# One-hots and part of the radial split kept in PSUM, and the last node tiles moved inside a branch, in a two-layer graph kernel

## What was changed

Bank 7 of PSUM, free in the first layer's loop, takes the plain one-hots of two blocks, a copy of the row 0..31 that they are compared with, a column of zeros for the split, and the split's `rest`. The second layer keeps its one-hots in SBUF. The work on the last two node tiles (`ending`) stands inside the branch of `in_order` (and again behind `late`), and so ahead of the skips over `is_far` and `late`; GpSimd begins the second layer's gathers once `y` is stored, and waits for `pre` ahead of block 3. The last tiles' buffers are moved out of the blocks that these gathers fill. In the last iteration TensorE does the node tile's `linear` ahead of the last block, and VectorE takes the last base from registers that are already loaded.

```diff
-        rad_in, rad_rest = carve(RN, RP), carve(RN, RP)
+        rad_in = carve(RN, RP)
...
-            used[0] = n * (4 * D + 10)
+            used[0] = 3 * K * D + n * (4 * D + 10)
...
+        plain0 = [banks[7][:, s * K * W:(s + 1) * K * W].rearrange("p (k n) -> p k n", k=K) for s in range(2)]
+        iota0 = banks[7][:, 2 * K * W:2 * K * W + W]
+        none0 = banks[7][0:RP, 2 * K * W + W:2 * K * W + W + 1].to_broadcast([RP, RN])
+        rad_rest = banks[7][0:RP, 512 - RN:512]
...
                 body(ITERS - 1, False, True, NE - 1)
+                ending()
             with engine.If(late):
...
-        def onehots(dve, dst, t):
+        def onehots(dve, dst, numbers, t):
-            return dve.tensor_tensor(dst[:, :, 0, :], iota[:].rearrange("p (o n) -> p o n", o=1).to_broadcast([P, K, W]),
+            return dve.tensor_tensor(dst, numbers.rearrange("p (o n) -> p o n", o=1).to_broadcast([P, K, W]),
                                      rel[:, bass.ds(t, K)].rearrange("p (k o) -> p k o", o=1).to_broadcast([P, K, W]), ALU.is_equal)
-        def scaled_onehots(dve, dst, t, built, c):
+        def scaled_onehots(dve, dst, plain, t, built, c):
             dve.wait_ge(built, c + 1)
-            return dve.tensor_tensor(dst[:, :, 1:5, :], dst[:, :, 0:1, :].to_broadcast([P, K, 4, W]), attr(t), ALU.mult)
+            return dve.tensor_tensor(dst[:, :, 1:5, :], plain.rearrange("p k (j n) -> p k j n", j=1).to_broadcast([P, K, 4, W]), attr(t), ALU.mult)
-        def split(dve, src, rest, parts, steps, m, n):
+        def split(dve, src, rest, parts, none, steps, m, n):
...
             if m == 0:
                 ins = dve.tensor_tensor(parts[:, 0, :], src, none, ALU.add)
             elif m == 1:
                 ins = dve.tensor_tensor(rest, src, parts[:, 0, :], ALU.subtract)
             elif m == 2:
+                none = zeros[0:src.shape[0], 0:1].to_broadcast(list(src.shape))
                 ins = dve.tensor_tensor(parts[:, 1, :], rest, none, ALU.add)
             else:
                 ins = dve.tensor_tensor(parts[:, 2, :], rest, parts[:, 1, :], ALU.subtract)
...
 # SyncE, first layer; the same on the other engines
-                found = iterations(sp, body)
+                def ending():
+                    for s in range(U):
+                        sp.wait_ge(gathered[0][s], (ITERS - (s >= LASTQ)) * 16 * K)
+                    for h in range(2):
+                        sp.dma_start(idx[h][:], a["src"][h]).then_inc(idx_loaded[1][h], 16)
+                    sp.wait_ge(rad_stored, 48 * ITERS)
+                    for q in range(U):
+                        load_radial(sp, rad[q], q, rad_loaded[q])
+                    for n, t in enumerate(LAST):
+                        nodes0.store(sp, t, n)
+                    nodes0.all_stored(sp, NT)
+                found = iterations(sp, body, ending)
...
 # GpSimd
                     for q in range(U):
+                        if table is y_dram and q == 3:
+                            nodes0.all_stored(pool, NT)
                         gather_block(pool, 0, q, True, table, loaded, landed, freed)
...
-                nodes0.all_stored(pool, NT)
+                pool.wait_ge(nodes0.y_stored, 16 * NT)
                 gather_all(y_dram, idx_loaded[1], gathered[1], summed[1])
...
 # TensorE, first layer's body and ending
+                        if tile is not None and last and q == LASTQ - 1:
+                            nodes0.linear(pe, tile)
                         pe.wait_ge(operands_ready, c + 1)
...
-                            if q == 4:
+                            if q == 4 and not last:
                                 nodes0.linear(pe, tile)
...
+                def ending():
+                    staggered(pe, nodes0.sums, nodes0.transposes, nodes0.linear)
...
 # VectorE, start and first layer's body
+                dve.memset(banks[7][:, 2 * K * W + W:2 * K * W + W + 1], 0.0)
+                dve.wait_ge(iotas_set, 1)
+                dve.tensor_copy(iota0, iota[:]).then_inc(iotas_set, 1)
...
-                        onehots(dve, hot[s], t).then_inc(onehot_built[0], 1)
-                        scaled_onehots(dve, hot[s], t, onehot_built[0], c).then_inc(operands_ready, 1)
+                        onehots(dve, plain0[s], iota0, t).then_inc(onehot_built[0], 1)
+                        scaled_onehots(dve, hot[s], plain0[s], t, onehot_built[0], c).then_inc(operands_ready, 1)
...
-                            split(dve, rad_in, rad_rest, rad_parts, rad_split, q - 1, i + 1)
+                            split(dve, rad_in, rad_rest, rad_parts, none0, rad_split, q - 1, i + 1)
...
-                        add_sums(dve, USED, banks[(USED - 1) % 2], load_bases(USED - 1, 1)[0], summed[0], added[0])
+                        add_sums(dve, USED, banks[(USED - 1) % 2], bases[LASTQ], summed[0], added[0])
```

More of the change, by code:

```diff
@@ L128, in build @@
             early_x = []
-            for lo, end in ((shared0, shared0 + 2 * BE), (rad_lo, rad_lo + 2 * RN)):
+            for lo, end in ((shared0, shared0 + 2 * BE), (rad_lo, rad_lo + RN + 3 * RN // 2)):
                 used[0] = lo + n * D
@@ L140, in build @@
         banks = [psum_all[:, n, :] for n in range(8)]
+        plain0 = [banks[7][:, s * K * W:(s + 1) * K * W].rearrange("p (k n) -> p k n", k=K) for s in range(2)]
+        iota0 = banks[7][:, 2 * K * W:2 * K * W + W]
+        none0 = banks[7][0:RP, 2 * K * W + W:2 * K * W + W + 1].to_broadcast([RP, RN])
+        rad_rest = banks[7][0:RP, 512 - RN:512]
+        assert 2 * K * W + W + 1 + RN <= 512
         w_of = [psum_all[:, 4 + 2 * s:6 + 2 * s, :].rearrange("p b (h d) -> p (b h) d", h=2)[:, 0:K, :] for s in range(2)]
@@ L178, in load_flags, with iterations @@
             return [engine.value_load(flags[0:1, n:n + 1], min_val=0, max_val=1) for n in range(3)]
-        def iterations(engine, body, found=None, before_flags=lambda: None):
+        def iterations(engine, body, ending, found=None, before_flags=lambda: None):
             body(0, True, False, None)
@@ L219, in attr @@
             return sh[:, bass.ds(t, K), :].rearrange("p k (j o) -> p k j o", o=1).to_broadcast([P, K, 4, W])
-        def onehots(dve, dst, t):
-            return dve.tensor_tensor(dst[:, :, 0, :], iota[:].rearrange("p (o n) -> p o n", o=1).to_broadcast([P, K, W]),
+        def onehots(dve, dst, numbers, t):
+            return dve.tensor_tensor(dst, numbers.rearrange("p (o n) -> p o n", o=1).to_broadcast([P, K, W]),
                                      rel[:, bass.ds(t, K)].rearrange("p (k o) -> p k o", o=1).to_broadcast([P, K, W]), ALU.is_equal)
-        def scaled_onehots(dve, dst, t, built, c):
+        def scaled_onehots(dve, dst, plain, t, built, c):
             dve.wait_ge(built, c + 1)
-            return dve.tensor_tensor(dst[:, :, 1:5, :], dst[:, :, 0:1, :].to_broadcast([P, K, 4, W]), attr(t), ALU.mult)
-        def split(dve, src, rest, parts, steps, m, n):
+            return dve.tensor_tensor(dst[:, :, 1:5, :], plain.rearrange("p k (j n) -> p k j n", j=1).to_broadcast([P, K, 4, W]), attr(t), ALU.mult)
+        def split(dve, src, rest, parts, none, steps, m, n):
             if m:
                 dve.wait_ge(steps[m - 1], n)
-            none = zeros[0:src.shape[0], 0:1].to_broadcast(list(src.shape))
             if m == 0:
@@ L721, in body @@
                         nodes0.store(sp, tile)
-                found = iterations(sp, body)
+                def ending():
[10 more added lines that the diff above has]
+                found = iterations(sp, body, ending)
                 is_far, late, _ = found
-                for s in range(U):
-                    sp.wait_ge(gathered[0][s], (ITERS - (s >= LASTQ)) * 16 * K)
                 with sp.If(is_far):
@@ L760, in body @@
                         nodes1.store(sp, tile)
-                iterations(sp, body, found)
+                def ending():
+                    for n, t in enumerate(LAST):
+                        nodes1.store(sp, t, n)
+                    nodes1.all_stored(sp, NT)
+                iterations(sp, body, ending, found)
                 with sp.If(is_far):
@@ L768, in _ @@
                         nodes1.on_sync(sp, t, pre_dram)
-                for n, t in enumerate(LAST):
-                    nodes1.store(sp, t, n)
-                nodes1.all_stored(sp, NT)
+                    ending()
             @block.gpsimd
@@ L879, in _, with ending @@
                 is_far, late, in_order = found
+                def ending():
+                    for n, t in enumerate(LAST):
+                        nodes0.stage_sums(act, t, n, (added[0], USED))
+                    staggered(act, nodes0.root, nodes0.copy_transposed, nodes0.copy_y)
+                    for n, t in enumerate(LAST):
+                        nodes0.clear(act, t, n)
                 with act.If(in_order):
@@ L917, in body, with ending @@
                             nodes1.root(act, tile)
-                iterations(act, body, found)
```

(49 more changed lines are left out.)

## The computation

```python
# layer 0: gather x by src, products with edge_attr_4, sum by dst, linear, relu
m_agg = segment_sum(message(x[src], sh), dst)
x = layernorm(x + (x + relu(linear(m_agg))))
# layer 1: gather a linear map y of x by src, weight it by a two-step map of edge_attr_10
h = relu(edge_attr_10 @ W_fc1 / sqrt(10)) * sqrt(2)
w = h @ W_fc2 / sqrt(100)
s = segment_sum(w * y[src] * sh, dst)
x = layernorm(x + (self_interaction(x) + 0.5 * linear(s)))
```

## Baseline

| | |
|---|---|
| time, median of 3 runs | 4018.48 us (4015.63 to 4020.97) |
| the profiled execution: its time, its span | 4015.59 us, 4013.8 us |
| busy: GpSimd (POOL) | 3016.0 us (75%) |
| busy: TensorE (PE) / VectorE (DVE) / ScalarE (ACT) | 3199.4 us (80%) / 2018.9 us (50%) / 487.2 us (12%) |
| chain that ended last | POOL 54%, issue 33%, PE 5%, DMA 4%, DVE 2% |
| DVE in the first layer: L229 scaled one-hots, L223 one-hots | 288.0 us and 130.2 us, x515 each |
| DVE in the first layer: the four split steps L239, L241, L243, L245 | 35.0, 34.7, 34.5, 35.0 us, x87 each |
| DVE in the first layer: L441 residual's addition, L470 normalisation | 15.3 us and 18.1 us, x47 each |
| granted TensorE clock, 0 to 2100 us / 2100 to 2200 us | 0.65 / 1.00 |

### One profiled run, no edit

How to read it: one execution, slowest core, us unless ns; L and a number is a source line. 1 busy time by engine, 2 the same in 40 slices (tenths; PEclk the granted TensorE clock), 3 DMA queues, 4 the chain that set the end, 5 groups by cost and what they waited for, 6 DMA issues and landing times.

```text
span 4013.8 us, 105293 instructions
## 1 busy us (share of the span) xinstructions
PE 3199.4 (80%) x35999; PEld 2765.4 (69%) x35999; DVE 2018.9 (50%) x5656; ACT 487.2 (12%) x1135; POOL 3016.0 (75%) x3134
## 2 busy tenths in 40 slices
PE   5666666666666666766689999999999999999998
PEld 4555555555555555655577777777888888888887
DVE  4333333333444444444445555565566666666665
ACT  2000000000111111111011111111112121212222
POOL 7777777777777777777757777777777777777776
PEclk7555555556777777777789999999999999999999
DMA  4333333333333333333323333333333333333333
GB/s 121 76 74 74 75 74 74 74 74 83 83 85 85 83 85 84 84 86 85 88 66 79 78 78 78 78 78 78 78 82 84 86 85 86 84 87 85 86 85 74
DMA packets 324582, 327.77 MB, mean 82 GB/s; under 512 B 152990, under 2 KB 274185, under 8 KB 324329
## 3 DMA queue, kind: packets, MB, share of 16 engines
q0 software_dynamic: 150048, 256.28, 26.5%
q1 hardware_dynamic: 171903, 70.65, 7.5%
q10 hardware_dynamic: 2592, 0.36, 0.1%
HBM read 302.90 MB, written 24.06 MB: 81 GB/s over the span
## 4 chain that ended last, share of the span: by engine, by line
POOL 54%; issue 33%; PE 5%; DMA 4%; DVE 2%; POOLq 1%; SPq 1%; DVEq 0%; ACT 0%; ACTq 0%
POOL work L215 54%; PE psum_all L270 2%; DMA work<-y_dram,idx 2%; DMA work<-in_x,idx 1%; PE psum_all L274 1%; DMA work<-in_x 1%; PE psum_all L281 1%; POOLq L164 0%; PE psum_all L1006 0%; POOLq L787 0%; PE psum_all L277 0%; DVE work L260 0%; PE psum_all L404 0%; DMA idx<-in_src 0%; POOLq L166 0%
## 5 line engine op out<-in xcount | busy, mean ns | idle before, releaser
L215 POOL DMA_INDIRECT work<-in_x,idx x1563 | 1532.7, 981 | 476.9 <-issue 466.1
L215 POOL DMA_INDIRECT work<-y_dram,idx x1563 | 1482.4, 948 | 501.0 <-issue 447.3
L270 PE MATMUL psum_all<-work 128*128 128x128 f32 x6252 | 1211.8, 343 | 781.5 <-DMA work<-in_x,idx 371.9
L270 PEld LDWEIGHTS psum_all<-work 128*128 128x128 f32 x6252 | 1019.9, 241 | 940.9 <-DVE work L229 363.6
L294 DVE TENSOR_TENSOR acc<-acc,psum_all 128x160 f32 x1042 | 329.3, 316 | 731.6 <-PE psum_all L274 500.2
L229 DVE TENSOR_TENSOR work<-work,sh 128x384 f32<-128x384 f32 x1042 | 583.5, 560 | 139.8 <-DVE work L223 10.2
L1006 PE MATMUL psum_all<-fc,work 100*128 100x192 f32 x3126 | 651.5, 345 | 0.0
L256 DVE TENSOR_TENSOR work<-psum_all,work 128x384 f32<-128x384 f32 x521 | 290.6, 558 | 638.0 <-DMA work<-y_dram,idx 630.9
L1006 PEld LDWEIGHTS psum_all<-fc,work 100*128 100x128 f32 x3126 | 497.0, 190 | 91.0 <-issue 91.0
L274 PEld LDWEIGHTS psum_all<-work 128*32 128x32 f32 x12504 | 373.6, 139 | 101.6 <-issue 84.0
L274 PE MATMUL psum_all<-work 128*32 128x32 f32 x12504 | 439.8, 231 | 0.0
(11 more groups left out here) (85 smaller groups left out, 963.9 us busy)
## 6 DMA issues: line engine op xcount, KB each, us to landing
work<-in_x,idx POOLq DMA_INDIRECT x1563
work<-y_dram,idx POOLq DMA_INDIRECT x1563
rad_dram<-work SPq DMA_DIRECT2D x261, 45.0 KB
work<-rad_dram SPq DMA_DIRECT2D x521, 22.5 KB
work<-rad_dram SPq DMA_DIRECT2D x521, 15.0 KB
work<-rad_dram SPq DMA_DIRECT2D x521, 7.5 KB
work<-in_radial SPq DMA_DIRECT2D x87, 90.0 KB
idx<-in_src SPq DMA_DIRECT2D x348, 4.5 KB
```

The source lines that it names most:

```text
L215: pool.indirect_dma_start(gat[q][:, k, :], None, table, bass.IndirectOffsetOnAxis(idx[h][:, t:t + 1], 0)).then_inc(landed[q], 16)
L270: pe.matmul(bank[0].rearrange("p (j n) -> p j n", j=4), rows[:, k, 0:P], hots[:, k, 1:5, :], start=(k == 0), stop=(k == K - 1))
```

## On the chip

Faster: a run takes 1.6% less time than it did.

| | before | after |
|---|---|---|
| time, median | 4019.07 us (4015.63 to 4020.97, 4 runs) | 3954.57 us (3953.78 to 3956.58, 4 runs) |
| the profiled execution: time, span | 4015.59, 4013.8 us | 3956.58, 3954.8 us |
| first layer, from the first gather's start to the last gather's end | 2008.5 us | 1958.0 us |
| GpSimd idle between the layers | 25.1 us | 16.5 us |
| second layer, from the first gather's start to the end of the span | 1977.5 us | 1977.5 us |

The ratio is 0.9841, with a 95% interval of 0.9824 to 0.9858: 64.5 us less by the medians. The two profiled executions differ by 59.0 us; the one of before was the fastest of its four, the one of after the slowest. The trace lays these 59.0 us out without a rest: 50.4 us in the first layer's gathers, 8.6 us between the layers, nothing in the second layer.

The account below looks back on a forecast made before the run. The prediction took GpSimd issuing the 3126 indirect gathers to bound both layers. It summed 4018.5 - 44 (gathers) - 5 (hand-over) - 0.5 (waiting for y alone) + 1 (end) = 3970 us, with 8 chances in 10 between 3952 and 3992.

Parts of the forecast that it names:

- gathers no longer lengthened: First layer: gathers starting inside vector operations with two SBUF inputs get shorter; 44 us of an excess of about 52 us.
- the hand-over: Between the layers: last tiles ahead of skipped branches and earlier linear step, 5 us; waiting for y alone, 0.5 us.
- 1 us back at the end: After the last store: SyncE now skips two branches, which costs about 1 us.
- The two mechanisms that carry the sum: Shorter first-layer gathers, 44 us, and the earlier hand-over between the layers, 5 us.
- two small terms: Waiting for y alone between the layers, 0.5 us faster; SyncE's skipped branches after the last store, about 1 us slower.
- the share of the excess that goes: First-layer gathers: 85% of the 52 us goes, as about 68 of 590 us of two-operand SBUF work stays.
- the remaining 15%: First layer's two-operand SBUF work left: one split, the residual's second addition, the normalisation; about 68 of 590 us busy.
- The split's term: First layer: three of four split steps lose one SBUF operand; counted within the 44 us, no size of its own.
- The prediction's 5 us: Between the layers: last tiles come ahead of the skipped branches and the preceding tile's linear step earlier; 5 us back.
- waiting for `y` alone: Start of the second layer's gathers: waiting for y alone gives 0.5 us.
- The way to end slower: Longer gathers stay; skipped branches delay TensorE's and ScalarE's second-layer start, some 12 us net: 4030 us; slower 0.03.

## Afterwards

### Why the prediction was right, and where its sum was too small

The prediction was 3970 us from 4018.5 us: 44 us from gathers no longer lengthened, 5.5 us from the hand-over, 1 us back at the end. The kernel takes 3954.57 us, 15 us less than predicted. The two mechanisms that carry the sum were right; their sizes were too small, and two small terms did not show in the total.

**Main cause: the scaled one-hots no longer hold the first layer's gathers.** GpSimd issues gather after gather with 0.30 us between them, so what lengthens a gather lengthens the kernel. Before, 349 of the first layer's 1563 gathers were over 20 ns longer than 947 ns, 54 us together; 285 of these, 44 us, had started inside a scaled one-hots operation (VectorE, 128x384, both inputs in SBUF, 0.56 us) and no other. After, 9 are, 2 us together, and from the first gather to the last the layer takes 1958.0 us instead of 2008.5. With the plain one-hots alone put back into SBUF, so that the scaled operation again reads two SBUF inputs, the kernel took 4004.46 us: 49.9 us of the gain gone, 44.1 us of it in the first layer's gathers by the traces. The Trainium skill, "SBUF — State Buffer", section "Who interferes with whom", says that a VectorE instruction with two SBUF inputs contends with a GpSimd instruction that reads SBUF, and one with at most one SBUF input (outside the two-port modes) does not. The traces agree: 132 ns against 1 ns of lengthening at a start 0.30 us into the scaled one-hots, before and after.

**The step that was mis-sized: the share of the excess that goes.** The prediction took busy time as the measure: 68 of 590 us of two-SBUF-input work stays, so it let 85% of 52 us go, 44 us (that ratio itself gives 88%, 46 us). Nearly all of it went: the gathers are 53.6 us less busy, 3.1 us more lie between them, and the first layer is 50.4 us shorter by the trace. What counts is how many gathers start inside an operation while it holds them, not how long it is busy. A gather is held until 0.13 us before the operation's recorded end: 0.43 us after the start of the scaled one-hots (0.56 us), 0.27 us for the split's steps (0.40 us), 0.11 us for the plain one-hots (0.25 us). The plain one-hots also had two SBUF inputs and 130 us of busy time, but of 69 gathers that started inside them alone, 2 were lengthened, as most (42) started 0.16 to 0.18 us in, where the hold is over. The residual's addition and the normalisation, which the prediction left in the remaining 15%, keep their two SBUF inputs and did not matter: together under 0.1 us before. The split's term is not a fixed one: with the split alone put back into SBUF the kernel took 3955.4 us, 0.8 us more. With the one-hots in SBUF, so that they held gathers, the same edit was worth 7.1 us (4010.58 against 4003.44 us). 92 gathers started inside the first three split steps in the former kernel, and 19 where the scaled one-hots held none; what moves these starts was not tested.

**The hand-over: right in kind, somewhat too small.** Predicted 5.5 us; GpSimd's idle time between the layers fell from 25.1 to 16.5 us in the trace. The hand-over's changes alone gave 8.5 us (4010.58 against 4019.09 us, with an interval of some 4 to 11 us), and 7.3 us of idle time by their trace. The trace divides the 8.6 us by three points after the last gather: the last accumulation comes 2.2 us earlier (3.7 instead of 5.9 us), TensorE's first product for the last tiles a further 3.5 us (4.9 instead of 10.6 us), and from there to GpSimd's first gather it takes 11.6 instead of 14.5 us, 2.9 us less. The prediction's 5 us stands for the first two, which measured 5.7. The delay of these products has its cause in the trace: before, TensorE's sequencer spent 3.64, 0.24 and 3.06 us in three skipped branches ahead of them, until 2021.65 us. With TensorE's part alone moved back behind the branches (one run, on another chip) these skips took 3.37, 0.23 and 3.05 us, the products came 10.1 us after the last gather again, and GpSimd idled 24.0 us.

The prediction left out the third point, and it is not all the change's. Before, TensorE stood idle from 2016 to 2021 us, its granted clock was 0.62 from 2021 to 2027 us and 0.67 from there to 2033 us, and its 20 products took 4.80 us; in the changed kernel the clock stayed at 1.00 and they took 2.98 us. The Trainium skill, "TensorE: Matmul & The Clock Gate", Part 1, says that a gate sets the clock by how busy TensorE has been recently; these two traces agree. But with the hand-over's changes alone TensorE waited only 1.28 us before these products, its clock was still 0.69 over them, and they took 4.49 us. From TensorE's first product to GpSimd's first gather that kernel took 12.9 us, and the three other kernels with TensorE's tiles inside the branch took 13.2, 13.9 and 15.1 us. So the first two points (5.1 to 5.8 us in all five such kernels) are the change's, and the third is partly where the clock happened to stand.

That waiting for `y` alone helps (0.5 us expected) does not show: the first gather began 2.93 us after the last `y` store was issued, and 2.85 us before, when it waited for `pre` too.

**The end: predicted 1 us slower, measured no difference.** The second layer takes 1977.5 us from its first gather to the end in both. The term is there, but so is one that the prediction did not have. Before, TensorE's last edge sums came behind the loop's skipped branch (3.67 us, from 3995.31 to 3998.98 us); the change moved them inside, ahead of it. The timeline of before shows them starting a microsecond after their operands:

```profile
3997.32 0.81 DVE L260 TENSOR_TENSOR work<-psum_all,work 128x288 f32<-128x288 f32 x2
...
3999.12 1.35 PEld L270 LDWEIGHTS psum_all<-work 128*128 128x128 f32 x6 [3.19 <-DVE work L260]
...
4010.41 0.26 SPq L349 DMA_DIRECT2D out_rows<-work  x1
```

After:

```profile
3938.11 0.81 DVE L267 TENSOR_TENSOR work<-psum_all,work 128x288 f32<-128x288 f32 x2
...
3938.97 1.08 PEld L277 LDWEIGHTS psum_all<-work 128*128 128x128 f32 x6 [2.09 <-DVE work L267]
...
3949.99 0.26 SPq L356 DMA_DIRECT2D out_rows<-work  x1
```

The products start 0.05 us after VectorE's end (3938.92) instead of 0.99 us (3998.13): 0.9 us less. From the last store's issue to the end of the span it is 4.8 us instead of 3.4 (3954.8 - 3949.99, 4013.8 - 4010.41): 1.4 us more, and 4.6 to 5.2 us in the five other kernels that skip branches behind the store. About 0.8 us of it lies between the end of SyncE's wait for the store and the end of the span (1.1 instead of 0.4 us), where its skips now stand; no run took them away alone.

**The way to end slower** (the longer gathers stay, because they come from the first layer's other traffic; branches delay the second layer's first work) did not happen. TensorE's first product for the second layer did come after 5.3 us of issue (1978.79 us), behind the skipped branches, and the first operation on the `y` rows started 5.60 instead of 5.10 us after the first gather; but the second layer's gathers took 1958.4 us in both, so it cost nothing.

### What to carry to other kernels

Where GpSimd issues gathers back to back and sets the pace, look at VectorE's operations with two SBUF inputs that gathers start inside of, count those starts, and move one input of the worst operation to PSUM; its own duration need not change. Size such a term by the gathers that start inside an operation up to 0.13 us before its recorded end, not by busy time: one operation with 288 us of busy time (0.56 us each) was worth 49 us here, and another with 130 us (0.25 us each) and the same kind of operands nothing that could be seen. At a hand-over between phases put the short dependent work ahead of skipped branches on TensorE, where skipping a large one took 2.9 to 3.9 us in these kernels. Do not book a faster clock with it: of five kernels with the work so placed, three ran it at a lowered clock all the same.

### What the runs showed that was not expected

- The hold has a sharp edge. It ends 0.13 us before the recorded end, in operations of 0.56, 0.40 and 0.25 us alike (the last on a few gathers only: started 0.06 to 0.10 us in, they were some 25 to 45 ns longer), and a gather that starts at the same time as the operation, to 0.02 us, is not held (13 gathers, 1 ns). The one that comes second waits: scaled one-hots that start in the first 0.05 us of a first-layer gather took 0.57 us on average (0.59 at most) instead of 0.56, and later starts 0.56.
- Effects of this kind do not add. Moving the split was worth 7.1 us while the scaled one-hots held gathers, and 0.8 us when they did not.
- A skipped branch costs TensorE far more than the others. The trace of before has its sequencer in the loop's own skipped `If(late)` for 3.64 us and in the later `If(late)` for 3.06 us, where VectorE, ScalarE and SyncE take 0.04 to 0.06 us each; only `is_far` is short there too (0.24 us). In one run with three skips between its last edge sums and its next products, these came 5.2 us later (10.1 instead of 4.9 us after the last gather). Why the skips take TensorE so long the trace does not show.
